# The setup of a cross-attention kernel: other places for the image tokens' keys, the mask counts and the tail values, and stack copies issued from two queues

**Profile.** The page is one execution under the profiler, slowest core; times in us unless marked ns, Lnnn a source line. Parts: engine busy times, 40 slices in busy tenths (PEclk is TensorE's granted clock), DMA queues, the critical chain, the costliest instruction groups (busy, mean ns, idle before and its releaser), DMA issues.

```text
span 727.7 us, 18922 instructions
## 1 busy us (share of the span) xinstructions
PE 688.1 (95%) x6410; PEld 628.2 (86%) x6410; DVE 540.1 (74%) x1686; ACT 288.3 (40%) x626; POOL 213.5 (29%) x359
## 2 busy tenths in 40 slices
PE   4979778999999999999999999999999999999987
PEld 3567467989999998989999999999999989899876
DVE  5341539878787979797878788787879797978764
ACT  1031117153534435261617162535444261617061
POOL 7100004324150504142423324151505042423223
PEclk9879999999999999999999999999999999999979
DMA  9935954253434444433435263534344444434310
GB/s 266 323 98 137 267 147 121 66 155 92 136 90 134 102 127 103 140 89 102 130 89 156 68 163 82 147 96 127 98 127 103 133 96 125 104 92 114 90 49 37
DMA packets 79543, 89.52 MB, mean 123 GB/s; under 512 B 10680, under 2 KB 63416, under 8 KB 79492
## 3 DMA queue, kind: packets, MB, share of 16 engines
q1 hardware_dynamic: 79016, 88.45, 44.7%
q10 hardware_dynamic: 492, 0.61, 0.4%
HBM read 39.21 MB, written 10.62 MB: 68 GB/s over the span
## 4 chain that ended last, share of the span: by engine, by line
PE 75%; DMA 8%; DVE 7%; SPq 6%; issue 2%; ACT 1%; ACTq 0%; POOL 0%; DVEq 0%
PE psum L1019 32%; PE psum L1124 9%; PE psum L1076 7%; PE psum L1108 6%; PE psum L1103 5%; DMA q_stack<-aux_a 4%; SPq L457 3%; PE psum L1132 3%; PE psum L901 3%; PE psum L1133 2%; SPq L429 2%; DMA wo_raw<-in_L_xattn_w_v_ip 2%; PE psum L1147 2%; PE psum L980 2%; PE psum L1130 1%
## 5 line engine op out<-in xcount | busy, mean ns | idle before, releaser
L522 POOL TENSOR_TENSOR attn<-o_parts 128x128 f32<-128x128 f32 x160 | 73.8, 461 | 418.9 <-DVE o_parts L844 418.9
L803 DVE TENSOR_REDUCE neg_max<-psum 128x2 f32<-128x292 f32 x320 | 144.7, 452 | 64.0 <-PE psum L1076 63.4
L1019 PE MATMUL psum<-wo_both,at_hi 128*128 128x320 f32 x640 | 153.2, 313 | 0.0
L1019 PE MATMUL psum<-xt_hi,wq_hi 128*128 128x256 f32 x400 | 114.9, 287 | 1.4 <-DVE xt_lo L773 1.4
L1076 PE MATMUL psum<-k_stack,q_stack 104*128 104x154 f32 x640 | 112.6, 286 | 3.5 <-DVE neg_max L804 1.5
L1019 PE MATMUL psum<-xt_hi,wq_lo 128*128 128x256 f32 x400 | 112.1, 280 | 0.0
L1019 PE MATMUL psum<-xt_lo,wq_hi 128*128 128x256 f32 x400 | 112.0, 280 | 0.0
L831 DVE TENSOR_TENSOR p_lo<-psum,p_hi 128x512 f16<-128x512 f32 x160 | 107.9, 682 | 2.8 <-ACT psum L657 2.8
L1019 PEld LDWEIGHTS psum<-wo_both,at_hi 128*128 128x128 f32 x640 | 109.6, 188 | 0.0
L655 ACT ACTIVATE p_hi<-psum 128x512 f16<-128x512 f32 x160 | 95.3, 595 | 27.8 <-PE psum L1103 27.7
L1124 PE MATMUL psum<-v_tail,p_tail 128*128 128x264 f32 x320 | 102.0, 400 | 2.6 <-DVE p_lo L831 1.6
(11 more groups left out here) (93 smaller groups left out, 1260.3 us busy)
## 6 DMA issues: line engine op xcount, KB each, us to landing
q_stack<-q_hi SPq DMA_DIRECT2D x128, 96.0 KB
x_in<-in_x SPq DMA_DIRECT2D x16, 640.0 KB, 4.1
x_res<-in_x SPq DMA_DIRECT2D x16, 640.0 KB, 5.1
out<-out_sb SPq DMA_DIRECT2D x32, 320.0 KB
q_stack<-q_hi SPq DMA_DIRECT2D x128, 64.0 KB
q_stack<-q_lo SPq DMA_DIRECT2D x64, 96.0 KB
q_stack<-q_lo SPq DMA_DIRECT2D x64, 64.0 KB
q_stack<-aux_a SPq DMA_DIRECT2D x48, 64.0 KB, 2.4
```

The costliest lines, as they stand in the source:

```text
L522: nc.gpsimd.tensor_tensor(cols, o_parts[:, qt, 0:4, :], o_parts[:, qt, 4:8, :], ALU.add).then_inc(att_half, 1)
L803: nc.vector.tensor_reduce(dst[:, :, 0], src[:, :, 0:TEXT], AX_X, ALU.max, negate=True)
L1019: last = nc.tensor.matmul(ps, l(c), r(c), start=(i == 0), stop=(i == len(terms) - 1))
```

**Starting point.**

| what | before |
|---|---|
| time, median of 3 runs | 734.0 us |
| time of the profiled execution | 729.49 us |
| its span | 727.7 us |
| TensorE matmul busy | 688.1 us (95%) |
| VectorE busy | 540.1 us (74%) |
| ScalarE busy | 288.3 us (40%) |
| mean granted TensorE clock | 0.979 |
| first query product starts | 51.76 us |
| copies of the first query set issued by SyncE | 60.02 to 68.31 us, 0.6 us each |
| first S product starts | 71.88 us |
| second iteration starts (transpose of the maxima) | 88.86 us |

**Computes.**

```python
q = split(x @ w_q); k = split(text @ w_k); v = split(text @ w_v)
out_text = softmax(q k^T / sqrt(32)) v
inside = (xg >= x1) & (xg <= x2) & (yg >= y1) & (yg <= y2)     # 2048 grid points, 4 boxes
mask = [dummy x4: NEG where any box holds the point, ip x4: NEG where its box does not]
k_ip = split(ip @ w_k_ip); v_ip = split(ip @ w_v_ip)
out_ip = softmax(q k_ip^T / sqrt(32) + mask) v_ip
out = (out_text + out_ip) @ w_out + b_out + x
```

**Change tried.** Sizes of matrices and the steady iterations stay as they are. In the setup:

- The keys' weights come in three pieces in place of five, with the image tokens' key weights ahead of the last piece, in the buffer that later holds their value weights. The value weights of the image tokens are requested once the image tokens' key product is done, in place of behind the first query set's copies.
- TensorE makes counts 0 to 3 and the image tokens' keys ahead of text group 2, counts 4 to 7 ahead of group 3, and the image keys' transpose and the first block's transposes X ahead of group 4. The mask buffer holds both batches, and four banks in turn hold the counts.
- The tail values are made in four column tiles of 32 that have v_tail's row order, from a zero-padded rest_t, per batch: four units of 8 x 4 products, in place of one unit "rest" (8 x 2 products of 320 columns) and one unit "ip" (8 x 4). ScalarE copies them straight to v_tail, and the 16 small copies from v_rest and v_rest_ip to v_tail go away. All four are ahead of the first S.
- The main value units move later: six of the eight chunks of the first one lie in the first iteration, and the rest lies in the second.
- SyncE issues 8 of the 12 copies of k_stack0, ScalarE's queue the other 4, and the other way round for k_stack1. Of the 12 copies of each query set of the first block, ScalarE's queue issues the 4 of the low part.
- The splits of w_out move to other places of the second iteration.

```diff
-W_Q_PLACES = {3: (0, 1), 4: (2, 3, 4)}
-K_IP, K_IP_T = GROUPS, GROUPS + 1
+W_K_PIECES, W_V_PIECES = ((0, 1), (1, 3), (3, 5)), ((0, 2), (2, 4), (4, 5))
+PAD = 2 * REM + IP
...
-SP_FIRST = [(FRONT, "STK", 0), (NEXT, "XIN"), (FRONT, "STK", 1)]
+SP_FIRST = [(FRONT, "STK", 0), (FRONT, "STK", 1)]
+SP_SECOND = [
+    (BACK, "AUX", 0), (NEXT, "XIN"), (BACK, "AUX", 1), (BACK, "XRES"), (FRONT, "STK", 0), (FRONT, "STK", 1),
+    (BACK, "STORE", 0), (BACK, "STORE", 1),
+]
...
-V_UNITS = [("batch 0", 0, 512), ("batch 0", 512, D), ("rest", 0, D), ("ip", 0, D), ("batch 1", 0, 512), ("batch 1", 512, D)]
-V_SPLIT_TURN = {0: 0, 1: 1, 4: 2, 5: 3}
+V_UNITS = [("ip", 0), ("ip", 1), ("text", 0), ("text", 1),
+           ("main", 0, 0, 512), ("main", 0, 512, D), ("main", 1, 0, 512), ("main", 1, 512, D)]
+V_TAILS = 4
+V_BANKS = (5, 6, 7, 5, 6, 7, 5, 6)
 V_PLACES = {
-    (0, "S", 0, 0, 0): ((0, 0, 8), (1, 0, 8)), (0, "S", 0, 1, 0): ((2, 0, 4),), (0, "S", 1, 0, 0): ((2, 4, 8),),
-    (0, "S", 1, 1, 0): ((3, 0, 8),), (1, "S", 3, 0, 0): ((4, 0, 4),), (1, "S", 3, 1, 0): ((4, 4, 8),),
-    (1, "S", 4, 0, 0): ((5, 0, 8),),
+    (0, "S", 0, 0, 0): ((0, 0, 8), (1, 0, 8), (2, 0, 8), (3, 0, 8)), (0, "S", 0, 1, 0): ((4, 0, 1),), (0, "S", 0, 1, 1): ((4, 1, 2),),
+    (0, "S", 1, 0, 0): ((4, 2, 3),), (0, "S", 1, 1, 0): ((4, 3, 4),), (0, "S", 2, 0, 0): ((4, 4, 5),),
+    (1, "AUX", 0): ((4, 5, 6),), (1, "S", 3, 0, 0): ((4, 6, 8), (5, 0, 4)), (1, "S", 3, 0, 1): ((5, 4, 8),),
+    (1, "S", 3, 1, 0): ((6, 0, 3),), (1, "S", 4, 0, 0): ((6, 3, 6),), (1, "S", 4, 0, 1): ((6, 6, 8), (7, 0, 8)),
 }
-V_COPY_PLACES = {(0, "S", 0, 0, 0): (0, 1), (0, "S", 1, 0, 0): (2,), (0, "S", 1, 1, 0): (3,), (1, "Q", 1): (4,), (1, "ST", 0, 2): (5,)}
-V_SPLIT_PLACES = {(0, "S", 0, 0, 0): (0, 1), (1, "S", 4, 0, 0): (4,), (1, "S", 4, 0, 1): (5,)}
-W_O_PLACES = {("ST", 2, 0): 0, ("ST", 2, 1): 1, ("ST", 3, 0): 2, ("ST", 3, 1): 3, ("ST", 4, 0): 4}
-COUNTS = {0: (0, 3), 1: (3, 4), 3: (4, 7), 4: (7, 8)}
+V_COPY_PLACES = {(0, "S", 0, 0, 0): (0, 1), (0, "S", 0, 0, 1): (2, 3), (1, "Q", 0): (4,), (1, "Q", 1): (5,), (1, "ST", 0, 2): (6, 7)}
+V_SPLIT_PLACES = {(1, "S", 3, 0, 0): (4,), (1, "S", 3, 1, 0): (5,), (1, "S", 4, 0, 1): (6, 7)}
+W_O_HIGH = {("Q", 1): (0, 1), ("ST", 0, 2): (2, 3), ("ST", 1, 2): (4,)}
+W_O_LOW = {("S", 4, 0, 0): (0,), ("Q", 1): (1,), ("S", 4, 1, 0): (2,), ("S", 4, 1, 1): (3,), ("ST", 0, 0): (4,)}
...
+        def columns(w, g0, g1):
+            return w.rearrange("(c p) n -> p c n", p=P)[:, :, P * g0:P * g1]
+        def keys_to_stack(queue, b, parts):
+            for row, src in parts:
+                for j in range(4):
+                    queue.dma_start(k_stack[b][row:row + DH, j:HEADS:4, :].bitcast(F32),
+                                    src[DH * j:DH * (j + 1), :, b, :].bitcast(F32)).then_inc(s_kst[b], 16)
+        def queries_to_stack(queue, n, parts):
+            g0, g1 = (SET_A, SET_B)[n][0], (SET_A, SET_B)[n][-1] + 1
+            for row, part in parts:
+                src = q_hi if part == "hi" else q_lo
+                for j in range(4):
+                    queue.dma_start(q_stack[row:row + DH, 4 * g0 + j:4 * g1:4, :].bitcast(F32),
+                                    src[DH * j:DH * (j + 1), g0:g1, :].bitcast(F32)).then_inc(stack_in[n], 16)
...
             for b in range(BATCHES):
                 sp.dma_start(ctx_main[:, b, :], ctx[b, 0:P, :]).then_inc(s_ctx[b], 16)
-            for g in range(GROUPS):
-                sp.dma_start(w_kv[:, :, P * g:P * (g + 1)], column_group(wk, g)).then_inc(s_wk[g], 16)
+            for n, (g0, g1) in enumerate(W_K_PIECES):
+                if n == 2:
+                    sp.dma_start(w_k_ip, wk_ip.rearrange("(c p) n -> p c n", p=P)).then_inc(s_wk_ip, 16)
+                sp.dma_start(w_kv[:, :, P * g0:P * g1], columns(wk, g0, g1)).then_inc(s_wk[n], 16)
             sp.dma_start(x_in[:], x_rows[0:QB, :].rearrange("(a p) d -> p a d", p=P)).then_inc(x_loaded, 16)
-            sp.wait_ge(s_ctx_tr, 2 * BATCHES + 1)
-            sp.dma_start(w_k_ip[:], wk_ip.rearrange("(c p) n -> p c n", p=P)).then_inc(s_wk_ip, 16)
             sp.dma_start(wq_raw[:], wq.rearrange("(c p) n -> p c n", p=P)).then_inc(s_wq, 16)
-            for g in range(GROUPS):
-                sp.wait_ge(s_kp, g + 1)
-                sp.dma_start(w_kv[:, :, P * g:P * (g + 1)], column_group(wv, g)).then_inc(s_wv, 16)
-            def keys_to_stack(b):
-                for row, src in K_PARTS:
-                    for j in range(4):
-                        sp.dma_start(k_stack[b][row:row + DH, j:HEADS:4, :].bitcast(F32),
-                                     src[DH * j:DH * (j + 1), :, b, :].bitcast(F32)).then_inc(s_kst[b], 16)
-            def fill_tails(b):
-                for j in range(4):
-                    r = 32 * j
-                    rows = 64 * (j // 2) + REM * b
-                    sp.dma_start(v_tail[b][r:r + REM, :, VW * j:VW * j + DH], v_rest[rows:rows + REM, :, j % 2, :]
-                                 ).then_inc(s_vt[b], 16)
-                    sp.dma_start(v_tail[b][r + REM:r + TAIL, :, VW * (4 + j):VW * (4 + j) + DH],
-                                 v_rest_ip[r + IP * b:r + IP * (b + 1), :, :]).then_inc(s_vt[b], 16)
-            def before_aux():
-                keys_to_stack(1)
-                sp.wait_ge(s_vp, 4)
-                sp.dma_start(wo_raw[:, KC:2 * KC, :], wo.rearrange("(c p) n -> p c n", p=P)).then_inc(s_wo, 16)
-                sp.wait_ge(s_ones_all, BATCHES)
-                sp.wait_ge(s_vc, 4)
-                fill_tails(0)
-            def after_aux():
-                fill_tails(1)
-                sp.wait_ge(s_vp, len(V_UNITS))
-                sp.wait_ge(s_vt[0], 16 * 8)
-                sp.wait_ge(s_vt[1], 16 * 8)
-                sp.dma_start(bias[:], b_out.rearrange("(a n) -> a n", a=1).to_broadcast([P, D])).then_inc(s_bias, 16)
+            for n, (g0, g1) in enumerate(W_V_PIECES):
+                if n == 2:
+                    sp.wait_ge(xt_ready, NX)
+                    sp.dma_start(x_in[:], x_rows[QB:2 * QB, :].rearrange("(a p) d -> p a d", p=P)).then_inc(x_loaded, 16)
+                sp.wait_ge(s_kp, g1)
+                sp.dma_start(w_kv[:, :, P * g0:P * g1], columns(wv, g0, g1)).then_inc(s_wv, 16)
+                if n == 0:
+                    sp.wait_ge(s_kip, 1)
+                    sp.dma_start(w_v_ip, wv_ip.rearrange("(c p) n -> p c n", p=P)).then_inc(s_wv_ip, 16)
...
                 if not it.back:
-                    sp.wait_ge(s_klo, GROUPS + 1)
+                    sp.wait_ge(s_klo, GROUPS)
+                    sp.wait_ge(s_klo_ip, 1)
+                    sp.wait_ge(s_rows, BATCHES)
+                    keys_to_stack(sp, 0, K_PARTS[:2])
...
-                            src = q_hi if part == "hi" else q_lo
-                            for j in range(4):
-                                sp.dma_start(q_stack[row:row + DH, 4 * g0 + j:4 * g1:4, :].bitcast(F32),
-                                             src[DH * j:DH * (j + 1), g0:g1, :].bitcast(F32)).then_inc(stack_in[n], 16)
+                        queries_to_stack(sp, n, STACK_PARTS if it.back else [p for p in STACK_PARTS if p[1] == "hi"])
...
+            act.wait_ge(s_klo, GROUPS)
+            act.wait_ge(s_klo_ip, 1)
+            act.wait_ge(s_rows, BATCHES)
+            keys_to_stack(act, 0, K_PARTS[2:])
...
+                    if keys == "main":
+                        c0, c1 = cols
+                        last = nc.scalar.activation(v_main[b][:, c0 // DH:c1 // DH, 0:DH],
+                                                    ps[:, 0:c1 - c0].rearrange("p (h d) -> p h d", d=DH), ACT.Copy)
+                    else:
                         for j in range(4):
-                            rows = slice(32 * j, 32 * j + BATCHES * IP)
...
+                            rows, e = slice(32 * j, 32 * j + TAIL), j if keys == "text" else 4 + j
+                            last = nc.scalar.activation(v_tail[b][rows, :, VW * e:VW * e + DH],
+                                                        ps[rows, 0:GROUPS * DH].rearrange("p (g d) -> p g d", d=DH), ACT.Copy)
+                    last.then_inc(s_vc, 1)
...
+                        if not it.back and g in (3, 4):
+                            act.wait_ge(q_freed, 3 if g == 3 else GROUPS)
+                            queries_to_stack(act, g - 3, [p for p in STACK_PARTS if p[1] == "lo"])
...
+            def count_boxes(first, end):
+                for n in range(first, end):
+                    b, c = n // 4, n % 4
+                    if n >= 4:
+                        pe.wait_ge(s_mval, n - 3)
+                    nc.tensor.matmul(bank[n % 4][0:IP, :], pick[0:9, IP * b:IP * (b + 1)], inside[:, 512 * c:512 * (c + 1)],
+                                     start=True, stop=True).then_inc(s_cnt, 1)
+            def ip_keys():
+                pe.wait_ge(s_ctx_t, BATCHES + 2)
+                pe.wait_ge(s_wk_ip, 16)
```

(176 more changed lines are left out.)

177 lines of the change are left out of this document (77 added, 100 removed).

**Forecast.** TensorE, busy nearly always from about 150 us, bounds the kernel; only the second iteration's start and extra work can move. 13 us less 1, plus 2 to 3 for clock, gives 14 to 15: 719 us, between 711 and 727.

**After the run.** Faster: a run takes 2.3% less time than it did.

The changed kernel took 716.5 us (median of 4 runs, 715.07 to 717.42), the kernel before 733.69 us beside it (729.98 to 734.43). The ratio is 0.9767, with a 95% interval of 0.9741 to 0.9794: 17.2 us less.

What follows compares the result with a forecast made beforehand.

Steps and rivals of the forecast that it cites:

- First query product about 10 us earlier: Setup: text keys fill TensorE's waits of 5.1, 2.6 and about 2 us, and the clock stays up (about 2 us).
- First S near 60 us: Behind the query products: shorter issuing of stack copies, with four tail units filling TensorE's time; first S 12 us earlier.
- 9 issues in place of 13 on SyncE: Stack copies ahead of the first S: fewer issues one after the other on SyncE, about 2.5 us less.
- The first iteration 1 to 2 us shorter: First iteration: the 1.7 us wait for image value weights and VectorE's first-batch split go; second starts about 13 us earlier.
- The second iteration gives back 1 us: Second iteration: 3.8 us of main values added, last split's 3.8 us wait shrinks to 1 or 2; 1 us back.
- The sum: Whole kernel: 13 us less 1 is 12, plus 2 to 3 for the clock, 14 to 15 us in all.
- a higher clock in the gaps: Added to the 12 us left after the second iteration: a higher granted TensorE clock gives 2 to 3 us.

**Why the prediction was right.**

The kernel was forecast at 719 us, 711 to 727, and took 716.5 us (ratio 0.9767, interval 0.9741 to 0.9794).

**The main cause is the order of TensorE's work in the setup.** The kernel before put the first mask counts behind the first group of text keys. The grid comparison that they need (VectorE works out which grid points lie in each box) ends only at 19.8 us, so TensorE stood for 5.1 us, and the granted clock was 0.50 from 20 to 25 us. Later it waited 2.6 us for the image key rows, and 45 to 55 us ran at 0.58 and 0.50. The change puts the counts behind the second group of text keys, and the image keys and their transposes between the later groups, so that TensorE has work in these stretches: its clock reads 1.00 in every window from 0 to 65 us, and the first query product comes at 40.24 us in place of 51.76. With this order put back on all three engines and the rest of the change kept, the kernel took 729.4 us, ratio 0.9917: 11 of the 17 us (8 to 14) are the order's. The counts stood nearly as before there, and the image value weights and the second X were requested later, which goes into these 11 us. With only the first four counts put back one group, the changed kernel took 724.8 us, 7 us more by the ratios (4 to 10). With only the counts moved one group later in the kernel before, that one took 728.4 us against 734.6 beside it, 6 us less (4 to 7). So the place of the counts alone brings 6 to 7 us, shown from both sides.

**The clock** is part of it. Behind each hold the next work ran at the low level for a while: the second text key group took 6.19 us before where a group at the full level takes 4.20. The share not granted, 1 less the mean clock times the span, was 15.3 us in the profiled execution before (0.979 of 727.7) and 7.2 us after (0.990 of 715.6); with the median clock of 30 runs of the kernel before, 0.972, it is about 20 us. Idle time at the low level costs nothing, and the granted clock misses a slow start (last section), so these shares are not the cost. The Trainium skill, "TensorE: Matmul & The Clock Gate", section "HAM oscillation — how this bites in real kernels", tells of a kernel whose waits for data let the clock fall, so that the work behind each wait starts slow. This case's traces agree, with 0.50 behind the 5.1 us wait and 1.00 where it is taken away.

**First query product about 10 us earlier,** by taking away the waits of 5.1 and 2.6 us, some smaller ones and the low clock behind the second: right in kind and nearly in size, 11.5 us.

**First S near 60 us, by 2 us more from shorter issuing and TensorE's work in that time:** right in time, 59.60 us, but not by this step. Between the first query product and the first S the lead grew by 0.8 us only, and the query products had come 1.5 us earlier than forecast; that the two errors cancel is luck. Before, TensorE itself was held for the copies by 0.7 us only, as value products filled the time until 71.17 us:

```profile
71.88 0.64 PE L1076 MATMUL psum<-k_stack,q_stack 104*128 104x154 f32 x4 [0.71 <-DMA q_stack<-mask_scratch]
```

The forecast counted on 9 issues in place of 13 on SyncE to save 2.5 us; from the first issue to the last it took 7.4 us against 8.3, 0.9 less. Each issue had grown: SyncE's eight high-part copies of the first set took 6.60 us, 0.83 each, against 0.64 before (5.06 us for eight). ScalarE's queue issued at the same time, but it is not shown to be the reason: with SyncE issuing alone in the changed kernel, four of these copies took 3.27 us and four 3.35 us, 0.82 and 0.84 each, and all 13 issues 9.8 us. Against that, sharing saved 2.4 us. And the copies no longer ended last, as TensorE still made the last tail unit until 59.6 us. With all issues on SyncE the first S came 3.9 us later, but the kernel took 719.3 us, which can't be told from the changed kernel. SyncE's queue in the changed kernel (start and length in us):

```profile
48.63 6.60 SPq L384 DMA_DIRECT2D q_stack<-q_hi  x8
55.27 0.80 SPq L458 DMA_DIRECT2D q_stack<-mask_scratch  x1
```

The Trainium skill, "DMA: Bandwidth & Descriptors", section "Issuing engines are not separate DMA queues", says that issuing from several engines saves only the time of initiating a copy. The run with all issues on SyncE agrees as far as it goes: what differs is the issuing, 9.8 us in place of 7.4, and the kernel's time did not change measurably.

**The first iteration 1 to 2 us shorter,** by the end of the wait for the image value weights and the split of the first values: it was 2.2 us shorter (17.0 to 14.8), with a new wait inside that the forecast had not. ScalarE issues eight copies of the second key stack there, one behind the other from 59.64 to 65.00 us, and its copy of a transposed X waits for that. VectorE's row maxima stand behind the X in its order, so TensorE waited 2.6 us until 66.93 us. In the changed kernel:

```profile
60.94 4.06 ACTq L375 DMA_DIRECT2D k_stack<-k_hi  x6
65.10 1.08 ACT L568 ACTIVATE xt_hi<-psum 128x512 fp32r<-128x512 f32 x2 [4.21 <-PE psum L911]
66.93 0.45 PE L1097 MATMUL psum<-k_stack,q_stack 104*128 104x154 f32 x2 [2.57 <-DVE neg_max L818]
```

With all issues on SyncE only 0.2 us of this wait was left, and the first iteration took 12.6 us.

**The second iteration gives back 1 us,** by 3.8 us of value products more against a shorter wait for the last split: mis-sized. It took 59.5 us against 55.6, 3.9 us back. Value products in it grew from 9.1 to 13.4 us, and the split wait shrank from 3.8 to 2.1 us, as forecast. Not foreseen were two falls of the clock, to 0.66 from 95 to 100 us and to 0.73 from 110 to 115 us. The second stands behind a 1.7 us wait: the bias was issued behind the second maxima at 102.5 us, GpSimd, which waits for the bias ahead of its first addition, started at 108.81 us, VectorE could write the next parts (o_parts) only behind its additions, and TensorE waited for VectorE to free a bank. With the bias requested earlier the iteration took 56.8 us, though the time of the kernel (717.0 us) did not fall measurably. But with all issues on SyncE, where GpSimd started as late (109.35 us), it took 56.9 us at a granted clock of 1.00, so the bias is not shown to be the cause. TensorE was busy for 52.0 us of it there, and for 54.7 us in the changed kernel, with the same work. Taken against the 55.6 us, 56.9 us is 1.3 us back, near the forecast, and what is above it goes with the clock. How much of the 3.9 us is chance stays open: other kernels with the old value units, run as experiments, had second iterations of 57.3 and 59.3 us, so the 55.6 us of the trace before is at the quick end.

**The sum:** forecast 14 to 15 us, measured 17.2 us by medians and 12.1 us by the two profiled spans. The forecast had 12 us up to the end of the second iteration, where the traces have 10.6, and added 2 to 3 us for a higher clock in the gaps. That term has no row of its own, as the low clock behind the waits was already in the 10 us; from the third iteration on the traces differ by 1.5 us. The steps came from one quick execution of the kernel before (729.49 us) and were taken off the median of 734.0 us. That the total lands near the measured one in spite of this is in part luck. An execution of 735.97 us, of the kernel before with only the image value weights requested earlier, was behind the quick trace by 2.4 us at the first S, 4.3 at the second iteration, 6.0 at the third and 6.5 at the end. So that slower execution lost its time in the stretch that the change works on.

**The remaining 6 us** (ratio 0.9917 with the old order, so 4 to 8 us) belong to the tails made in place, the units moved, the shared issues and the weights together. With that kernel the first iteration took 11.7 us against 17.0. The shared issues brought 1.7 us by the ratios, which can't be told from nothing. The early value weights are hardly it: moved alone in the kernel before, they gave 735.1 us against 734.6. The tails, the places of the units and the larger pieces of the key weights were not tried alone, so which of them brings the rest stays open.

**What to carry to other kernels.**

Where one engine's result comes at a time of its own (here VectorE's grid comparison, at 19.8 us), give TensorE first the work that needs nothing of it; one line that moved the counts by one group was worth 0.8% here. A chain of waits (the work that ended last, followed back) that puts 13.2 us on a transfer tells who was last, not what the transfer costs: TensorE waited 1.7 us for it, and removing that wait alone gained nothing measurable. Before an engine is given copies to issue, look for what stands behind them in its own order, as eight issues on ScalarE held a copy for 4.2 us and TensorE for 2.6.

**What the runs showed of the hardware.**

The granted clock in the windows does not tell everything at the start. In the kernel after it reads 1.00 from 11 to 17 us, but the weight loads of the first text group took 0.34 us there, and the first two groups together took 10.84 us, where two at the full level take 8.4 (4.20 each). The trace before shows a load of 0.34 us too, at 21.88 us, where the granted clock was 0.50. In that trace the first group took 4.20 us at once. It is the only one of the eight traces that starts so: in the kernel before with the value weights early the first group took 5.76 us, and with the counts one group later the first two took 9.73 us together. The TensorE weight loads of the kernel after (start and length in us):

```profile
12.36 0.82 PEld L973 LDWEIGHTS psum<-ctx_t,w_kv 128*128 128x128 f32 x2
13.33 0.34 PEld L973 LDWEIGHTS psum<-ctx_t,w_kv 128*128 128x128 f32 x1
13.82 0.82 PEld L973 LDWEIGHTS psum<-ctx_t,w_kv 128*128 128x128 f32 x2
14.79 0.34 PEld L973 LDWEIGHTS psum<-ctx_t,w_kv 128*128 128x128 f32 x1 [0.15 <-issue]
```

A load at the full level takes 0.19 us in both traces. So the first products can take some 2 us more in one trace than in another, and it went against the changed kernel in this pair of traces. That is likely one part of the gap between 12.1 and 17.2 us; why the start differs was not tried.
